# Counting the edges of a graph block: 64 rows with separate key ranges in place of 48 rows with overlapping ones

**Trace summary.** One profiled execution on the slowest core, in us unless ns is written; L12 is line 12 of the kernel. 1 busy time (PEld: TensorE's weight loads), 2 busy tenths in 40 slices (PEclk: granted clock), 3 DMA queues, 4 the chain that ended last, 5 costly groups with the idle time before them and its releaser, 6 DMA issues.

```text
span 1070.3 us, 20088 instructions
## 1 busy us (share of the span) xinstructions
PE 1047.5 (98%) x6266; PEld 892.5 (83%) x6268; DVE 815.8 (76%) x1946; ACT 683.2 (64%) x1511; POOL 519.5 (49%) x520
## 2 busy tenths in 40 slices
PE   7999999999999999999999999999999999999996
PEld 5887888888888888888888888888789999999996
DVE  6897777868686867777778687767477888878786
ACT  5794565766667666667666667674486474656551
POOL 4102576677767776777677767772201111111111
PEclk9999999999999999999999999999999999999999
DMA  9067455566766676666666666665421111111101
GB/s 292 24 246 271 128 160 161 158 198 185 206 179 193 186 202 186 181 200 187 196 180 202 185 197 183 191 188 151 142 73 45 45 44 44 44 49 39 49 30 34
DMA packets 72547, 156.70 MB, mean 146 GB/s; under 512 B 11556, under 2 KB 38062, under 8 KB 72462
## 3 DMA queue, kind: packets, MB, share of 16 engines
q0 software_dynamic: 34896, 114.40, 37.1%
q1 hardware_dynamic: 37566, 41.22, 11.9%
HBM read 129.92 MB, written 25.67 MB: 145 GB/s over the span
## 4 chain that ended last, share of the span: by engine, by line
PE 93%; DVE 3%; ACT 2%; issue 1%; DMA 0%; ACTq 0%; DVEq 0%; SPq 0%
PE banks L1889 40%; PE banks L1866 14%; PE banks L2005 11%; PE banks L1907 9%; PE banks L2019 8%; PE banks L2024 4%; PE banks L1743 4%; PE banks L1838 1%; PE banks L1733 1%; ACT gf L1676 1%; ACT gh L1674 1%; DVE hot_src L923 0%; DMA dst_all<-in_dst 0%; PE banks L1877 0%; DVE hot_key L940 0%
## 5 line engine op out<-in xcount | busy, mean ns | idle before, releaser
L751 POOL DMA_INDIRECT row<-h_table,lists x385 | 436.5, 1134 | 215.3 <-issue 132.7
L1889 PE MATMUL banks<-tab,adj 128*128 128x512 f32 x1862 | 452.9, 392 | 1.3 <-ACT adj L1609 1.3
L1889 PEld LDWEIGHTS banks<-tab,adj 128*128 128x128 f32 x1862 | 347.9, 188 | 78.5 <-DVE tab L1044 1.4
L1604 ACT CAST adj<-banks 128x784 fp32r<-128x784 f32 x296 | 226.5, 817 | 216.2 <-PE banks L1866 216.2
L1156 DVE TENSOR_TENSOR hot_src<-iota_src,turned 128x1536 bf16<-128x1536 bf16 x152 | 146.5, 964 | 120.8 <-PE banks L1866 120.0
L1164 DVE TENSOR_TENSOR hot_key<-iota_key,turned 128x588 bf16<-128x588 bf16 (+1 forms) x456 | 199.7, 492 | 0.0
L1866 PEld LDWEIGHTS banks<-hot_key,hot_src 128*128 128x128 bf16 x1776 | 148.4, 145 | 39.3 <-issue 35.8
L1866 PE MATMUL banks<-hot_key,hot_src 128*128 128x147 bf16 (+1 forms) x1776 | 174.9, 247 | 0.6 <-ACT adj L1604 0.6
L2019 PE MATMUL banks<-W2s,gh 128*128 128x512 f32 x384 | 136.7, 397 | 0.6 <-DVE pre L1422 0.6
L1674 ACT ACTIVATE gh<-banks,b1e 128x384 fp32r<-128x384 f32 (+1 forms) x136 | 79.7, 586 | 87.7 <-PE banks L2005 87.5
L1621 ACT ACTIVATE hot_row<-iota,own_dst 128x128 fp32r<-128x128 f32 x385 | 127.1, 404 | 0.0
(11 more groups left out here) (234 smaller groups left out, 1166.3 us busy)
## 6 DMA issues: line engine op xcount, KB each, us to landing
h_table<-tab SPq DMA_DIRECT2D x5, 2048.0 KB, 8.7
xin<-in_x SPq DMA_DIRECT2D x49, 128.0 KB, 4.0
x_dram<-x SPq DMA_DIRECT2D x49, 128.0 KB, 2.8
row<-h_table,lists POOLq DMA_INDIRECT x385, 3.8
x1f<-x_dram POOLq DMA_DIRECT2D x16, 384.0 KB, 3.8
out<-res SPq DMA_DIRECT2D x48, 128.0 KB, 1.7
W1a<-in_W POOLq DMA_DIRECT2D x8, 512.0 KB, 6.0
xs<-in_x SPq DMA_DIRECT2D x2, 1536.0 KB, 13.8
```

The source lines that it names most:

```text
L751: g.indirect_dma_start(out=row[:, u, :].bitcast(F32), out_offset=None, in_=h_table, in_offset=bass.IndirectOffsetOnAxis(ap=lists[:, m % 2, ...
L1604: s.copy(adj[k][:, :].rearrange("p (q n) -> p q n", n=P)[:, :, at:at + 2 * GN].rearrange("p q (b n) -> p q b n", b=2), bank_pairs[j][:, :, ...
L1889: last = mm(acc[k][:, :], adj[k][:, q * P:(q + 1) * P], tab[:, q, :], start=(at == 0), stop=(at == T - 1), skip_group_check=True)
```

**Old kernel.**

- median of 3 runs: 1071.02 us (1070.64 to 1071.76)
- profiled execution: 1071.76 us
- its span: 1070.3 us
- TensorE matmul busy: 1047.5 us, 98%
- TensorE weight load busy: 892.5 us, 83%
- VectorE busy: 815.8 us, 76%
- ScalarE busy: 683.2 us, 64%
- GpSimd busy: 519.5 us, 49%
- granted TensorE clock: 0.997 of full speed

**Reference program.**

```python
xn = layernorm(x)
deg = segment_sum(1, dst); dinv = rsqrt(deg)              # 0 where deg is 0
h = xn @ W
agg = segment_sum(h[src] * (dinv[src] * dinv[dst])[:, None], dst) + b
x = x + where(agg > 0, agg, prelu_a * agg)
x = x + ffn(layernorm(x))     # two of eight experts, gelu, layer norm
```

**Change tried.** A block now has 64 rows, one for each pair of nodes. The four rows of a bank write four separate ranges of 98 columns, where three wrote windows of 147, 196 and 147 columns that overlap. A step builds 16 columns of `hot_src` in place of 12, and all its keys in one instruction in place of three. The start of a row is the first edge of its pair, so that the arithmetic on six cuts (`later`, `pick`) is gone. The degree count at the start keeps its 12 columns a step (`DC`), now within a buffer that is 16 wide.

```diff
-GN = 8
-GROUPS = P // GN
-CPG = 3
-WINDOWS = ((0, 3), (2, 6), (5, 8))
-CUTS = (0, 2, 3, 5, 6, 8)
-ROWS = GROUPS * CPG
+NODES = 2
+ROWS = P // NODES
+BANK_NODES = 8
+BANKS = P // BANK_NODES
+PER = BANK_NODES // NODES
+CUTS = (0, NODES)
 STEPS = 4
-SG = GROUPS // STEPS
-SC = SG * CPG
+SG = BANKS // STEPS
+SC = SG * PER
+DC = 12
...
-    KEYS = GN * T
+    KEYS = NODES * T
+    BANK_KEYS = BANK_NODES * T
...
-        hot_key = sb("hot_key", [P, 2, WIN_AT[CPG]], BF16)
+        hot_key = sb("hot_key", [P, 2, SC * KEYS], BF16)
...
-                    one_hot(hot_src[:, k, :, :], iota_src[:, :, :], run_val[:, 0, cols]).then_inc(ones_ready, 1)
+                    one_hot(hot_src[:, k, :, 0:DC], iota_src[:, :, 0:DC], run_val[:, 0, cols]).then_inc(ones_ready, 1)
...
-                    v.tensor_tensor(hot_src[:, kk, :, :].rearrange("p n (j c) -> p n j c", j=CPG), iota_src[:, :, :].rearrange("p n (j c) -> p n j c", j=CPG),
-                                    rows_turned(b, 0).rearrange("p (o j g) -> p o j g", o=1, j=CPG)[:, :, :, s * SG:(s + 1) * SG].to_broadcast([P, P, CPG, SG]),
+                    v.tensor_tensor(hot_src[:, kk, :, :], iota_src[:, :, :],
+                                    rows_turned(b, 0)[:, s * SC:(s + 1) * SC].rearrange("p (o c) -> p o c", o=1).to_broadcast([P, P, SC]),
                                     ALU.is_equal).then_inc(hot_ready, 1)
 
-                def key_rows(b, s, j):
-                    lo, hi = WIN[j]
-                    at = j * GROUPS + s * SG
-                    shape = [P, SG // PAIR, hi - lo, PAIR]
-                    v.tensor_tensor(hot_win[s % 2][j], iota_key[:, lo:hi, :].rearrange("p (o n) c -> p o n c", o=1).to_broadcast(shape),
-                                    rows_turned(b, 1)[:, at:at + SG].rearrange("p (b o c) -> p b o c", o=1, c=PAIR).to_broadcast(shape),
+                def key_rows(b, s):
+                    shape = [P, SC // PAIR, KEYS, PAIR]
+                    v.tensor_tensor(hot_own[s % 2], iota_key[:, :, :].rearrange("p (o n) c -> p o n c", o=1).to_broadcast(shape),
+                                    rows_turned(b, 1)[:, s * SC:(s + 1) * SC].rearrange("p (b o c) -> p b o c", o=1, c=PAIR).to_broadcast(shape),
                                     ALU.is_equal).then_inc(hot_ready, 1)
...
                 for s in range(STEPS):
-                    at = HOT_AT + s * (1 + CPG)
-                    between[at] = lambda s=s: source_rows(0, s)
-                    for j in range(CPG):
-                        between[at + 1 + j] = lambda s=s, j=j: key_rows(0, s, j)
+                    between[HOT_AT + s * PER] = lambda s=s: source_rows(0, s)
+                    between[HOT_AT + s * PER + 2] = lambda s=s: key_rows(0, s)
...
-                    for q in range(SC):
+                    for q in range(DC):
                         last = mm(deg[:, 0:T], hot_src[:, k, :, q], hot_run[k][:, q // PAIR, :, q % PAIR],
                                   start=(c == 0 and q == 0), stop=True, skip_group_check=True)
...
-                        for j, (lo, hi) in enumerate(WIN):
-                            last = mm(adj_ps[g][:, lo:hi], hot_src[:, kk, :, j * SG + g], hot_win[kk][j][:, g // PAIR, :, g % PAIR],
+                        for j in range(PER):
+                            c = g * PER + j
+                            last = mm(adj_ps[g][:, j * KEYS:(j + 1) * KEYS], hot_src[:, kk, :, c], hot_own[kk][:, c // PAIR, :, c % PAIR],
                                       start=(j == 0), stop=True, skip_group_check=True)
```

More of the change, by code:

```diff
@@ L54, in edge_columns @@
 def edge_columns(E):
-    assert RANGE % (2 * SC) == 0
+    assert RANGE % (2 * DC) == 0
     return -(-(-(-E // P)) // RANGE) * RANGE
@@ L73, in gnn_ffn_kernel @@
     EDGES = P * COLS
-    KEYS = GN * T
-    GROUP_BITS = GROUPS.bit_length() - 1
+    KEYS = NODES * T
+    BANK_KEYS = BANK_NODES * T
     NCUT = len(CUTS)
[L77 to L81, removed]
+    assert NCUT * T <= 512
+    HSTEPS = COLS // DC
     SEG = COLS // SEGS
     POS_BITS = SEG.bit_length()
-    RSTEPS = SEGS * USED // SC
+    RSTEPS = SEGS * USED // DC
     NRANGE = COLS // RANGE
@@ L96, in gnn_ffn_kernel @@
     HOT_AT, COUNT_AT = SPLIT + 1, SPLIT + 6
-    assert COUNT_AT + GROUPS == T
+    assert COUNT_AT + BANKS == T
     assert FIX_ENDS[-1] == HELD and FIX_ENDS[HELD - 1] < FIRST
@@ L153, in gnn_ffn_kernel @@
     assert T % 4 == 1 and T == NG * GT + 1 and NG % 2 == 0
-    assert T * P << POS_BITS < 1 << 24 and COLS % SEGS == 0 and SEG <= 256 and SEGS * USED % SC == 0
-    assert HSTEPS % 2 == 0 and STEPS % 2 == 0 and KEYS <= 512 and MID <= 256
-    assert CUTS == (WINDOWS[0][0], WINDOWS[1][0], WINDOWS[0][1], WINDOWS[2][0], WINDOWS[1][1], WINDOWS[2][1]) and CUTS[0] == 0 and CUTS[-1] == GN
+    assert T * P << POS_BITS < 1 << 24 and COLS % SEGS == 0 and SEG <= 256 and SEGS * USED % DC == 0
+    assert HSTEPS % 2 == 0 and STEPS % 2 == 0 and BANK_KEYS <= 512 and KEYS <= 256
+    assert ROWS == STEPS * SC and SC % PAIR == 0 and DC <= SC and T * DC <= SC * KEYS
     x1_dram = nc.dram_tensor("x1_dram", (T * P, D), F32, kind="Internal").ap()
@@ L187, in gnn_ffn_kernel @@
         row_g = sb("row_g", [BOTH, 1], I32)
-        row_j = sb("row_j", [BOTH, 1], I32)
         row_key = sb("row_key", [BOTH, 1])
-        row_is = sb("row_is", [BOTH, CPG])
         first_key = sb("first_key", [BOTH, NP])
@@ L193, in gnn_ffn_kernel @@
         overfull = sb("overfull", [P, 1])
-        deg_sb = sb("deg_sb", [P, T])
         lost = sb("lost", [BOTH, 1])
@@ L211, in gnn_ffn_kernel @@
         key_row = sb("key_row", [BOTH, P], BF16)
-        hot_win = [[hot_key[:, k, WIN_AT[j]:WIN_AT[j + 1]].rearrange("p (b n c) -> p b n c", b=SG // PAIR, c=PAIR) for j in range(CPG)] for k in range(2)]
-        hot_blk = [hot_key[:, k, 0:T * SC].rearrange("p (n c) -> p n c", c=SC) for k in range(2)]
-        hot_run = [hot_key[:, k, 0:T * SC].rearrange("p (b n c) -> p b n c", b=SC // PAIR, c=PAIR) for k in range(2)]
+        hot_own = [hot_key[:, k, :].rearrange("p (b n c) -> p b n c", b=SC // PAIR, c=PAIR) for k in range(2)]
+        hot_blk = [hot_key[:, k, 0:T * DC].rearrange("p (n c) -> p n c", c=DC) for k in range(2)]
+        hot_run = [hot_key[:, k, 0:T * DC].rearrange("p (b n c) -> p b n c", b=DC // PAIR, c=PAIR) for k in range(2)]
         turned = sb("turned", [P, 2, 2, BOTH], BF16)
@@ L276, in gnn_ffn_kernel @@
         cut = room("cut", [BOTH, NCUT, T])
-        later = room("later", [BOTH, CPG - 1, T])
-        width = room("width", [BOTH, CPG, T])
-        pick = room("pick", [BOTH, 2, T])
+        width = room("width", [BOTH, T])
         zero = room("zero", [P, P])
+        deg_sb = room("deg_sb", [P, T])
         block_key = room("block_key", [BOTH, NP])
@@ L310, in gnn_ffn_kernel @@
         run_int = [room(f"run_int{i}", [P, SEGS, USED], I32) for i in range(4)]
-        run_val = room("run_val", [P, 3, RSTEPS * SC], BF16)
+        run_val = room("run_val", [P, 3, RSTEPS * DC], BF16)
         over_run = room("over_run", [P, SEGS])
@@ L539, in is_dense @@
             eng.wait_ge(flag_ready, 1)
-            return eng.value_load(flag[0:1, 0:1], min_val=0, max_val=EDGES + CPG * T * ROWS + T) == 0
+            return eng.value_load(flag[0:1, 0:1], min_val=0, max_val=EDGES + T * ROWS + T) == 0
         def by_runs(eng):
@@ L682, in _ @@
             g.iota(position[:, :], [[0, SEGS], [1, SEG]], base=1, channel_multiplier=0, allow_small_or_imprecise_dtypes=True).then_inc(position_made, 1)
-            for buf, pattern, base in ((iota_blk, [[1, T], [0, PAIR]], 0), (iota_src, [[1, P], [0, SC]], 0), (iota_wide, [[1, KEYS]], -MID)):
+            for buf, pattern, base in ((iota_blk, [[1, T], [0, PAIR]], 0), (iota_src, [[1, P], [0, SC]], 0), (iota_wide, [[1, KEYS]], 0)):
                 g.iota(buf[:], pattern, base=base, channel_multiplier=0, allow_small_or_imprecise_dtypes=True).then_inc(iota_made, 1)
@@ L702, in _ @@
             for i, node in enumerate(CUTS):
-                cols = below[:, i, :].rearrange("p (j g) -> p j g", g=GROUPS)
+                cols = below[:, i, :].rearrange("p (h r) -> p h r", r=ROWS)
                 g.affine_select(out=cols, in_=cols, compare_op=ALU.is_gt, fill=0.0, base=node,
-                                pattern=[[0, 2 * HALF // GROUPS], [GN, GROUPS]], channel_multiplier=-1).then_inc(consts, 1)
+                                pattern=[[0, 2], [NODES, ROWS]], channel_multiplier=-1).then_inc(consts, 1)
             def load_tile(d, k):
@@ L928, in _ @@
                 for c in range(RSTEPS):
-                    k, cols = c % 2, slice(c * SC, (c + 1) * SC)
-                    pairs_of = [P, SC // PAIR, T, PAIR]
+                    k, cols = c % 2, slice(c * DC, (c + 1) * DC)
+                    pairs_of = [P, DC // PAIR, T, PAIR]
                     def by_pair(row):
@@ L947, in degree_step @@
                     dve.wait_ge(counted, c + 1)
```

(54 more changed lines are left out.)

**Outcome.** Slower: a run takes 2.0% more time than it did.

The kernel got slower: 1091.62 us (1090.83 to 1093.64) against 1070.98 us (1069.44 to 1071.76) for the kernel before, a ratio of 1.0196 with a 95% interval of 1.0185 to 1.0208. That is 21 us; 1070.0 us was predicted, with a range up to 1079.

What follows compares the result with a forecast made beforehand. TensorE was taken as the limit from 300 to 600 us, so the price of a counting matmul decides: -6 to +1.5 us over 148 steps, taken as -1 us, with VectorE's work unchanged, gave 1070.0 us, range 1063 to 1079.

Steps and rivals of the forecast that it cites:

- VectorE's work would stay the same: One-hot instructions: hot_src adds 0.3 us a step, one key instruction for three takes about as much away; VectorE has spare time.
- VectorE judged by its sum alone: One-hot work per step: 2048 elements for 1536 in hot_src, 1568 for 1960 in the keys, taken to balance.
- the floor: Counting matmuls: 98 columns cost 59 to 62 ns, probably the weight load, not 55; 148 steps change by -6 to +1.5 us.
- The prediction's own path to slower: Counting matmuls: weight load 16 elements apart, or uncovered by 98 columns, costs 66 ns; about 1080 us; slower overall 0.29.

**Why the prediction was wrong.**

**What it got right.** It held that VectorE's work would stay the same and that VectorE would not become the limit. Its busy time went from 815.8 to 803.1 us, and its waits for the count grew. It also held that 98 columns lie under a floor, so that the number of matmuls and not the columns sets the count's price: with 49 columns in place of 98, which leaves out half of the counts, the kernel took 1079.20 us against 1078.53 (both with the one-hot instructions cut in halves).

**The step that failed: VectorE judged by its sum alone.** The prediction added up VectorE's elements, found the two sides equal and left it there. But the change made few long instructions out of more short ones: 1.23 and 0.97 us in place of 0.96, 0.46, 0.56 and 0.46. A gather on GpSimd (an indirect DMA, 1.01 us undisturbed) that begins within a one-hot instruction of VectorE first waits until this one ends, and then takes 0.97 us; so did 9 in 10 of the 310 gathers that met one in the two kernels, within 0.02 us. The mean gather went from 1134 to 1273 ns, the longest from 1.78 to 2.05 us.

**And GpSimd was not looked at.** The row for 300 to 600 us had it busy for 222 us, with 198 instructions and 0.30 us idle ahead of each: 282 of 300 us were gone. 139 ns more for a gather filled it (299 of 300 us), and from there on TensorE waited for gathered rows. This is the main cause of the slowdown, 13 of 21 us. It is shown from two sides: with each one-hot instruction cut in two halves, at the same work, the kernel took 1078.53 us in place of 1091.62, and the gathers 1140 ns; with the gathers left out and the long instructions kept it took 1078.29 us. In both, TensorE's gathered matmuls take 100.0 us from start to start, where they took 114.1 in the slower kernel and 99.5 in the kernel before. In the kernel before the gathers cost nothing (1070.60 us without them, 1070.57 with them).

**A term that was mis-sized: the floor.** The prediction took 59 to 62 ns for a matmul of 98 columns, from twelve matmuls of 49 columns in 0.71 us, and got -6 to +1.5 us for 148 steps. The count takes 65 ns each: 1.04 us a step in place of 0.98, which is +8 us, and with no gathers in either kernel the difference is 7.7 us (1078.29 against 1070.60). Within the groups the two are alike: the counting matmuls start 63 ns apart, and those of 49 columns in the degree count 62 ns. The difference lies at the edge: in the degree group that was read the second matmul starts 29 ns after the first, which makes the group shorter than 12 x 62 ns, while the counting group's second starts 105 ns after its first, which makes it longer than 16 x 63 ns. Why the two begin so differently stays open. The prediction's own path to slower, 66 ns a matmul and about 1080 us, came near to this term in size, but a distance of 16 columns in the weight load, one of its two reasons, doesn't matter: the degree count, with columns 12 apart before and 16 apart after, takes 0.71 and 0.72 us.

The Trainium skill, page "SBUF — State Buffer", section "SBUF: two separate sides", says that VectorE and GpSimd share a pair of SBUF ports as an exclusive lock, that the first to start holds it for its whole instruction, and that a VectorE instruction with two SBUF inputs takes part in this against a GpSimd instruction that reads SBUF. The one-hots have two inputs in SBUF, and a gather reads its list of rows from there. The trace agrees on VectorE's side: a gather that met a one-hot with 0.90 us still to go took 1.86 us, and halving the instructions shortened the gathers. Gathers that met an addition of two arrays in SBUF with 0.37 us to go took 1.25 to 1.26 us, while those that met an instruction with one of its inputs in PSUM took 1.01 to 1.02. On GpSimd's side it does not: the next one-hot began at once, at 497.10, while that gather went on to 498.06. That the ports are the cause was not tried by itself.

The Trainium skill, page "TensorE: Matmul & The Clock Gate", section "Back-to-back issue gap", gives about 81 ns for a matmul of 128 columns in a row of weight loads and matmuls. No run here has 128 columns, but in the kernel before a counting matmul of 147 columns, with a weight load of its own like all of them, is followed inside a group by the next start after 73 to 75 ns, and in the changed kernel one of 98 columns after 63 ns. So the trace does not agree with that figure, and the measurements decide.

**What to carry to other kernels.**

When a change merges VectorE instructions, ask which DMAs GpSimd issues meanwhile: one gather can be held up for the rest of the single VectorE instruction that it meets, so long instructions cost more however equal the sums are, and cutting them in halves gave 13 us back here. Look at an engine that feeds the critical one with its fixed gaps added to its busy time (here 222 us that were 282 of 300), since a busy share of 74% hid that it was nearly full. And for small matmuls, count matmuls and not columns, with the price of a whole group at its own place, edges included.

**What was not expected of the hardware.**

- A gather that begins within a VectorE one-hot instruction is held until that instruction ends, not until the run of them ends: 0.97 us from there to its own end, for 9 in 10 of 310 gathers within 0.02 us, in the kernel before and after. With instructions of a quarter of the length this fails for some: 22 of 231 gathers were held by two or three in a row.
- A VectorE instruction with an input in PSUM held none: 33 gathers that began within one took 1.01 to 1.02 us.
- Longer instructions of the same total cost more: 0.24 us for each gather so met before, 0.70 us after, while VectorE's one-hot time fell from 346 to 333 us.
- A matmul with weights of its own costs 65 ns at 49 and at 98 columns alike, and 82 ns on the mean at 147 to 196; going from 49 to 98 columns was free.
